# Local layers of a Macaron block: where the layer norm of the MLP is centred, scaled and shifted

**Profile.** The page is one execution under the profiler, slowest core; times in us unless marked ns, Lnnn a source line. Parts: engine busy times, 40 slices in busy tenths (PEclk is TensorE's granted clock), DMA queues, the critical chain, the costliest instruction groups (busy, mean ns, idle before and its releaser), DMA issues. The chain is left out here.

```text
span 2248.1 us, 46231 instructions
## 1 busy us (share of the span) xinstructions
PE 2058.4 (92%) x16800; PEld 1069.5 (48%) x16800; DVE 1640.5 (73%) x1913; ACT 1451.7 (65%) x3162; POOL 1002.0 (45%) x864
## 2 busy tenths in 40 slices
PE   6899999999999787999999999868999999999996
PEld 3555555555555342343434434335555555555553
DVE  4788888878888458666666666257787888888884
ACT  5777677767776441666666666647776776677773
POOL 3866667666666221000000000027666766666661
PEclk9999999999999896999999999899999999999998
DMA  3111111111110033010101010011111111111111
GB/s 109 27 24 23 23 23 41 33 31 24 28 24 21 11 99 104 23 34 33 43 24 44 27 40 23 1 38 27 27 23 22 25 42 29 34 23 23 23 24 45
DMA packets 55789, 75.51 MB, mean 34 GB/s; under 512 B 8813, under 2 KB 28097, under 8 KB 55653
## 3 DMA queue, kind: packets, MB, share of 16 engines
q1 hardware_dynamic: 55653, 73.68, 12.8%
HBM read 30.79 MB, written 8.39 MB: 17 GB/s over the span
## 5 line engine op out<-in xcount | busy, mean ns | idle before, releaser
L1265 DVE TENSOR_REDUCE nm<-psr 128x1 f32<-128x640 f32 (+6 forms) x352 | 353.1, 1027 | 140.8 <-PE psr L906 139.5
L1578 POOL TENSOR_TENSOR pr<-pr,psum_e 128x512 f32<-128x512 f32 x256 | 261.2, 1041 | 368.8 <-DVE psum_e L1049 368.5
L1591 POOL TENSOR_TENSOR t<-qkn,rope_n 128x512 f32<-128x512 f32 x256 | 396.2, 1568 | 49.7 <-DVE qkn L1071 49.7
L1437 ACT ACTIVATE pr<-ps,nmax 128x128 f32<-128x128 f32 x1024 | 277.5, 387 | 10.6 <-DVE nmax L1099 10.1
L1425 ACT ACTIVATE prT<-psr 128x512 f32<-128x512 f32 x256 | 139.9, 596 | 194.3 <-PE psr L749 193.3
L1514 ACT ACTIVATE y_in<-ps 128x512 f32<-128x512 f32 x308 | 177.6, 597 | 130.1 <-PE ps L929 109.2
L1597 POOL TENSOR_TENSOR t<-t 128x512 f32<-128x512 f32 x128 | 221.6, 1731 | 85.7 <-DVE t L1081 77.0
L690 PE MATMUL ps<-wqkv_s,hs 128*128 128x512 f32 x512 | 246.0, 603 | 14.6 <-DVE qkn L1071 6.0
L1614 POOL COPY gel<-y_att 128x256 f32<-128x256 f32 x16 | 6.3, 400 | 527.7 <-PE ps L942 527.6
L1514 ACT ACTIVATE t<-ps 128x512 f32<-128x512 f32 (+2 forms) x290 | 144.8, 529 | 114.3 <-PE ps L929 79.3
L1099 DVE TENSOR_REDUCE nmax<-ps 128x8 f32<-128x1024 f32 x128 | 155.9, 1218 | 72.0 <-PE ps L735 71.8
(11 more groups left out here) (180 smaller groups left out, 4196.8 us busy)
## 6 DMA issues: line engine op xcount, KB each, us to landing
vprev<-vown SPq DMA_DIRECT2D x260, 128.0 KB, 2.3
prT<-scratch_q SPq DMA_DIRECT2D x24, 144.0 KB
pr<-scratch_k SPq DMA_DIRECT2D x24, 144.0 KB
wqkv_s<-wqkv SPq DMA_DIRECT2D x4, 768.0 KB, 4.4
qkn<-scratch_q SPq DMA_DIRECT2D x20, 144.0 KB
vown<-scratch_k SPq DMA_DIRECT2D x20, 144.0 KB
oT<-scratch_q SPq DMA_DIRECT2D x20, 144.0 KB
qT<-scratch_k SPq DMA_DIRECT2D x20, 144.0 KB
```

What stands on the lines that cost most here:

```text
L1265: dve.tensor_reduce(nm[:, g % 2, heads[0]:heads[0] + len(heads), t], where[:, :, 0:(t + 1) * P] if 2 <= t < 4 else flat, axis=AX, op=ALU.m ...
L1437: last = act.activation(pr[:, u, j, :], ps_s[:, j // 4, (j % 4) * P:(j % 4 + 1) * P], ACT.Exp, bias=nmax[:, u, j:j + 1])
L1578: pool.tensor_tensor(half, half, psum_e[:, b % 2, 1, 4 * h:4 * h + 4].unsqueeze(2).broadcast_to([P, 4, P]), ALU.mult).then_inc(p_norm.sem, 1)
L1591: pool.tensor_tensor(dst, src, tab, ALU.mult).then_inc(t2_done.sem, 1)
```

**Starting point.**

| quantity | value |
|---|---|
| time, median of 3 runs | 2251.12 us (2249.19 to 2254.75) |
| time of the profiled execution | 2250.0 us |
| its span | 2248.1 us |
| granted TensorE clock, mean | 0.97 |
| TensorE matmul busy | 2058.4 us (92%) |
| VectorE busy | 1640.5 us (73%) |
| ScalarE busy | 1451.7 us (65%) |
| GpSimd busy | 1002.0 us (45%) |

**Reference program.**

```python
def _layer(x, wqkv, qs, ksc, wo, lg, lb, w1, b1, w2, b2):   # DIM 128, HID 341
    ...                                                     # local attention over windows of 64, 8 heads
    x = x + o @ wo
    h = shift_token(x)
    mu = h.mean(-1, keepdims=True)
    var = h.var(-1, keepdims=True)
    h = (h - mu) / jnp.sqrt(var + 1e-05) * lg + lb
    h = h @ w1 + b1
    a, g = jnp.split(h, 2, axis=-1)
    h = a * jax.nn.gelu(g, approximate=False)
    x = x + h @ w2 + b2
    return x
...
    for l in range(DEPTH):          # DEPTH = 2
        x = _layer(x, ...)
...
x = L0_attn_x                       # (4, 1024, 128)
x = x + 0.5 * _L0_ffn_ref(_layernorm(x, axis=-1), ...)
x = x + _L0_attn_ref(_layernorm(x, axis=-1), ...)
x = x + 0.5 * _L0_ffn_ref(_layernorm(x, axis=-1), ...)
```

**Patch.** The mean product multiplies the tokens by the centring matrix `cent` in place of `ones`, so that its result in PSUM is already centred. ScalarE squares it there. VectorE no longer subtracts a mean and no longer applies the norm's scale and shift: it multiplies the centred tokens in PSUM by `rstd` at the end of slot 3 of the same step, and the product is `hn`, the input of the MLP. The scale is multiplied into the rows of `w1` and the shift goes as `w1.T @ shift` into the MLP's biases. Both are done once, before the first norm, for both layers, and the results go to DRAM, from where each layer loads them. Because the mean's bank is now read until then, `FREED["mean"]` names `hn_done`. On VectorE the reciprocals of slot 1 and the third gated chunk change their places.

```diff
@@ banks
-                 "mean": hc_done, "var": lnv_done}
+                 "mean": hn_done, "var": lnv_done}
@@ sync
+            sp.dma_start(w1_raw, w1.rearrange("l p n -> p l n")).then_inc(fold_in, 16)
+            sp.dma_start(cols_p[:], cols.rearrange("l p c -> p l c")).then_inc(fold_in, 16)
...
-                sp.dma_start(w1_s[:], w1[l]).then_inc(w1_in, 16)
+                sp.dma_start(w1_s[:], scratch_w[l]).then_inc(w1_in, 16)
...
-                sp.dma_start(cols_s[:], cols[l]).then_inc(w2_in, 16)
+                sp.dma_start(cols_s[:], scratch_c[l]).then_inc(w2_in, 16)
...
             load_wo(0)
+            sp.wait_ge(fold_bias, 2)
+            sp.wait_ge(fold_done, DEPTH)
+            sp.dma_start(scratch_w.rearrange("l p n -> p l n"), w1_raw).then_inc(fold_out, 16)
+            sp.dma_start(scratch_c.rearrange("l p c -> p l c"), cols_p[:]).then_inc(fold_out, 16)
+            sp.wait_ge(fold_out, 32)
             load_mlp(0)
@@ tensor
-                        need(pe, hn_done, *tile2, 2)
+                        pe.wait_ge(w2_in, 48 * (tile2[0] + 1))
+                        need(pe, hn_done, *tile2, 1)
...
-                    pe.matmul(bank("mean", 0), ones[:], y_att[:, :, bass.ds(tile1[1] * P, P)], start=True, stop=True).then_inc(mean_ps.sem, 1)
+                    pe.matmul(bank("mean", 0), cent[:], y_att[:, :, bass.ds(tile1[1] * P, P)], start=True, stop=True).then_inc(mean_ps.sem, 1)
...
+            pe.wait_ge(fold_in, 32)
+            for l in range(DEPTH):
+                for h in range(2):
+                    for j in range(CH):
+                        at = (2 * l + h) * CH + j
+                        last = pe.matmul(psr[0:CHN[j], 3, at:at + 1], w1_raw[:, l, h * HID + j * P:h * HID + j * P + CHN[j]],
+                                         cols_p[:, l, 7:8], start=True, stop=True)
+            last.then_inc(fold_ps, 1)
             norm(0, xf, EVEN_FIRST, 4)
@@ vector
+            dve.wait_ge(fold_ps, 1)
+            for rows, j in ((slice(0, P), slice(0, 2)), (slice(0, CHN[2]), slice(2, 3))):
...
+                dve.tensor_tensor(bias, bias, more, ALU.add).then_inc(fold_bias, 1)
+            for l in range(DEPTH):
+                dve.tensor_scalar(w1_raw[:, l, :], w1_raw[:, l, :], cols_p[:, l, 6:7], None, ALU.mult).then_inc(fold_done, 1)
...
-                def centre():
...
-                    dve.tensor_tensor(hc[:].rearrange("p (b t) -> p b t", b=B), y_att[:, :, bass.ds(tile1[1] * P, P)],
-                                      bank("mean", 0).rearrange("p (b t) -> p b t", b=B), ALU.subtract).then_inc(hc_done.sem, 1)
-
-                def layer_norm():
...
-                    dve.tensor_tensor(hc[:], hc[:], rstd[:], ALU.mult).then_inc(hn_done.sem, 1)
...
-                    dve.tensor_scalar(hn[:], hc[:], cols_s[:, 6:7], cols_s[:, 7:8], ALU.mult,
-                                      ALU.add).then_inc(hn_done.sem, 1)
+                def scale_centred():
...
+                    need(dve, rstd_done, *tile1, 1)
+                    need(dve, a_ps, *tile1, 0)
+                    dve.tensor_tensor(hn[:], bank("mean", 0), rstd[:], ALU.mult).then_inc(hn_done.sem, 1)
 
                 for s in range(B):
-                    if s == 0:
-                        layer_norm()
...
                     if s < 2:
                         sum_exponentials(s)
+                    if s == 1:
+                        reciprocals(s)
...
-                    reciprocals(s)
+                    if s != 1:
+                        reciprocals(s)
...
-                    if s == 3:
-                        centre()
-                        if ahead is not None:
-                            stage(*ahead)
+                    if s == 3 and ahead is not None:
+                        stage(*ahead)
...
-                    if s == 1:
-                        gated(2)
...
                         rope_sum(s)
+                    if s == 1:
+                        gated(2)
+                    if s == 3:
+                        scale_centred()
@@ scalar
-                    need(act, hc_done, *tile1, 1)
-                    act.activation(hq[:], hc[:], ACT.Square).then_inc(hq_done.sem, 1)
+                    need(act, mean_ps, *tile1, 1)
+                    act.activation(hq[:], bank("mean", 0), ACT.Square).then_inc(hq_done.sem, 1)
```

More of the change, by code:

```diff
@@ L84, in program @@
         cent = sb("cent", [P, P])
+        cols_p = sb("cols_p", [P, DEPTH, 9])
         mask = sb("mask", [P, NT, P], BF16)
@@ L172, in program @@
         scratch_q = nc.dram_tensor("scratch_q", (HEADS, GD, 3, S), BF16, kind="Internal").ap()
+        scratch_w = nc.dram_tensor("scratch_w", (DEPTH, P, 2 * HID), F32, kind="Internal").ap()
+        scratch_c = nc.dram_tensor("scratch_c", (DEPTH, P, 9), F32, kind="Internal").ap()
         scratch_k = nc.dram_tensor("scratch_k", (HEADS, 3, GD, S), BF16, kind="Internal").ap()
@@ L206, in program @@
         mean_ps = one("mean_ps", 1)
-        hc_done = one("hc_done", 1)
         hq_done = one("hq_done", 1)
@@ L211, in program @@
         rstd_done = one("rstd_done", 1)
-        hn_done = one("hn_done", 2)
+        hn_done = one("hn_done", 1)
         g_ps = one("g_ps", CH)
@@ L228, in program @@
         ident_in = sem("ident_in")
+        fold_in = sem("fold_in")
+        fold_ps = sem("fold_ps")
+        fold_bias = sem("fold_bias")
+        fold_done = sem("fold_done")
+        fold_out = sem("fold_out")
         cent_done = sem("cent_done")
@@ L287, in program @@
             "vector": [v_sb[1], hs_ready, ss_red, qkn_done, t1_done, rot_done, max_done,
-                       esum_done, rsum_done, y1_done, hc_done, hn_done, glu_done, yo_done],
+                       esum_done, rsum_done, y1_done, hn_done, glu_done, yo_done],
             "scalar": [rn_log, rn_done, sq_done, qkt_sb, pt_sb, o2_sb, v_sb[0], v_sb[2], v_sb[3], exp_done, hq_done, lnv_done, rstd_done,
@@ L348, in centred_bank @@
             return (ps_qk, ps_s)[p % 4 // 2][:, p % 2, :]
+        w1_raw = gel[:].rearrange("p a b -> p (a b)")[:, 0:DEPTH * 2 * HID].rearrange("p (l n) -> p l n", l=DEPTH)
         EVEN_FIRST = list(range(0, BLOCKS, 2)) + list(range(1, BLOCKS, 2))
@@ L668, in norm @@
                 for p in range(BLOCKS):
+                    if k == 0 and p == 3:
+                        pe.wait_ge(fold_bias, 2)
                     spread(k, p)
@@ L1008, in _ @@
                 dve.tensor_copy(xT[:, :, i * P:(i + 1) * P], psr[:, i % 4, :].rearrange("p (b t) -> p b t", b=B)).then_inc(xt_odd, 1)
+            dve.wait_ge(fold_ps, 1)
+            for rows, j in ((slice(0, P), slice(0, 2)), (slice(0, CHN[2]), slice(2, 3))):
+                bias = cols_p[rows, :, 0:2 * CH].rearrange("p l (h j) -> p l h j", h=2)[:, :, :, j]
+                more = psr[rows, 3, 0:DEPTH * 2 * CH].rearrange("p (l h j) -> p l h j", l=DEPTH, h=2)[:, :, :, j]
+                dve.tensor_tensor(bias, bias, more, ALU.add).then_inc(fold_bias, 1)
+            for l in range(DEPTH):
+                dve.tensor_scalar(w1_raw[:, l, :], w1_raw[:, l, :], cols_p[:, l, 6:7], None, ALU.mult).then_inc(fold_done, 1)
             def norm(k, dst, order, skewed):
@@ L1153, in attention_out @@
                     last.then_inc(y1_done.sem, 1)
-                def centre():
+                def scale_centred():
                     if tile1 is None:
                         return
-                    need(dve, mean_ps, *tile1, 1)
-                    need(dve, y1_done, *tile1, 1)
-                    need(dve, hn_done, *tile1, 0)
-                    dve.tensor_tensor(hc[:].rearrange("p (b t) -> p b t", b=B), y_att[:, :, bass.ds(tile1[1] * P, P)],
-                                      bank("mean", 0).rearrange("p (b t) -> p b t", b=B), ALU.subtract).then_inc(hc_done.sem, 1)
-                def layer_norm():
[L1166 to L1169, removed]
-                    dve.tensor_tensor(hc[:], hc[:], rstd[:], ALU.mult).then_inc(hn_done.sem, 1)
-                    need(dve, hn_done, *tile2, 1)
-                    need(dve, a_ps, *tile2, 0)
-                    dve.wait_ge(w2_in, 48 * (tile2[0] + 1))
-                    dve.tensor_scalar(hn[:], hc[:], cols_s[:, 6:7], cols_s[:, 7:8], ALU.mult,
-                                      ALU.add).then_inc(hn_done.sem, 1)
+                    need(dve, rstd_done, *tile1, 1)
+                    need(dve, a_ps, *tile1, 0)
+                    dve.tensor_tensor(hn[:], bank("mean", 0), rstd[:], ALU.mult).then_inc(hn_done.sem, 1)
                 for s in range(B):
-                    if s == 0:
-                        layer_norm()
                     if s == 1:
@@ L1460, in deviation @@
                     need(act, lnv_done, *tile1, 1)
+                    need(act, hn_done, *tile1, 0)
                     act.activation(rstd[:], hq[:], ACT.Exp, scale=-0.5).then_inc(rstd_done.sem, 1)
```

**Estimate beforehand.** TensorE was taken to set the pace of the local layers, VectorE counting only where TensorE waits. The sum was 2251 - 18.8 (`hn` wait) - 3 (drains) + 3 (new waits) + 2 (prologue) = 2234 us, range 2221 to 2247.

**Effect.** The kernel now needs 1.7% less time.

The changed kernel takes 2213.2 us (median of 4 runs, 2210.1 to 2214.0), the kernel before 2251.7 us in the same comparison. The ratio is 0.983 with a 95% interval of 0.981 to 0.984: 38.5 us faster, well over twice the 17 us that were forecast.

The account below looks back on a forecast made before the run.

Parts of the forecast that it names:

- The full 18.8 us of waiting for `hn` are the gain: MLP's first product on TensorE: its idle time before `hn`, 18.8 us in all, was counted fully as gain.
- first reductions of the next step come about 2 us sooner: VectorE, start of the next step: earlier reductions should keep ScalarE and GpSimd from taking the gain back; no term.
- VectorE sheds 2.4 us a step: VectorE's norm work: operations of 1.69, 0.74 and 0.68 us go, one PSUM product of 0.7 us comes; about 2.4 us shed.
- 3 us at the drains, 3 us back as other waits: Two pipeline drains, norm's chain bare: 3 us gained; 3 us reappear as waits for ScalarE and GpSimd.
- The mean's bank just fits, 0 us: End of slot 3: product ends near 604.5, before the next step's first transposes, at 604.64 before; charged 0 us.
- the prediction's slower case: Mean's bank: product ends 1 us too late in each of 32 steps, near 2257 us; chance of slower 0.07.
- 2 us in the prologue: Prologue: the fold's twelve narrow products go ahead of the norm's first sums; charged 2 us.

**Why the prediction was right and wrong.**

**The direction was right, the size was not.** Forecast were 2234 us (2221 to 2247); measured were 2213.2 us against 2251.7 before, ratio 0.983 (0.981 to 0.984).

**The main cause.** A step takes one tile of 128 tokens of all four batches and has four slots, each from one projection's start on TensorE to the next; `hn` is the normalised input of the MLP. In the kernel before, VectorE began slot 0 of each step with two operations on the norm, up to the moment 5.49 us into the slot when it began to sum the exponentials of the softmax. That sum releases GpSimd's normalisation, and this releases TensorE's transposes of the probabilities; from the start of the sum to the end of the slot there are 5.96 us, which makes the measured 11.45. The change shortens the norm's work in front of the sum from 2.59 to 0.80 us (first norm operation to sum: 603.79 to 606.38 before, 590.98 to 591.78 after), the sum starts at 3.65 us, and the slot falls to 10.30 us, at which TensorE's own work and its earlier waits bind. Over the third to the fifteenth step of both passes, 26 in all, slot 0 gives 28.1 of the 35.2 us by which these steps are shorter. The order of work on VectorE (the reciprocals of slot 1 and the third gated chunk change places, the two swaps below) brings about 5 us. The proof is the changed kernel with two idle products put behind the one that makes `hn`: `hn` is as early as in the change (3.52 us), the MLP's product starts as early (5.16 us), only the sum starts late again (5.34 us). It takes 2246.3 us, so that 33.1 of the 38.5 us are gone. The opposite case, an early sum with a late `hn`, was not run. There the MLP's product would start at 5.62 us in place of 5.17, and an estimate from these two starts is 10.30 + 0.45 = 10.75 us for slot 0. So the early `hn` alone brings nothing, but the full gain probably needs both.

**"The full 18.8 us of waiting for `hn` are the gain."** This step failed, in a way that a list of waits invites. The wait was there (0.77 us in most steps) and it went, but it was not the last wait of its slot. With `hn` early and the sum late the kernel is only about 5 us faster than before (2246.3 against 2251.2 us beside it). Even these 5 us are not the wait's: the sum starts 0.15 us earlier than in the kernel before (5.34 and 5.49), which shortens slot 0 by 0.14 us, and slot 2 is shorter by the two swaps. The 0.77 us saved are spent again a little later at the transposes. What counted was what the prediction had only as a side effect: "first reductions of the next step come about 2 us sooner". It was given the task of keeping the gain, and no term of the sum. The sum of the exponentials came 1.84 us sooner, and slot 0 became 1.15 us shorter in most steps, 28.1 us over 26 steps.

**"VectorE sheds 2.4 us a step."** The mechanism was right: 0.68 us of centring in slot 3, and 1.79 us ahead of the sum. The first part was worth nothing by itself (slot 3 takes 9.15 us without it and 9.17 with it). The second was worth nearly all. That the product from PSUM takes 0.7 us was a good estimate (0.68 measured). Its value is not only that it is one operation in place of two: made from two SBUF tiles while GpSimd is at work it took 1.77 us, and with the centring on VectorE but the fold kept the kernel took 2223.2 us. So the fold with the two swaps brought some 29 us and the product from PSUM the last 10.

**"3 us at the drains, 3 us back as other waits."** The runs do not show the 3 us at the drains. From the start of a pass's last slot to the end of its last MLP product, the first pass takes 55.4 us in place of 58.0, and the second 59.3 in place of 58.7: 2.0 us less in all. The granted clock of these stretches went the same ways, from 0.85 to 0.91 in the first and from 0.91 to 0.86 in the second, so what the norm itself gave there stays open. New waits did appear, as 8.3 us in which the MLP's product waits for ScalarE to free its bank, but they were part of a slot that ended earlier anyhow.

**"The mean's bank just fits, 0 us."** Right for the change: `hn` is done at 591.66 us and the transposes start at 591.88, and TensorE waits 2.3 us in all for it. It was rightly named as the strongest way to lose: with one further product on VectorE in slot 3 the transposes waited for `hn` in 30 cases, 42.4 us in all, and the time rose to 2243.9 us. There 30.7 us came back. That this is near the 32 us of the prediction's slower case is luck: the case charged 1 us for 1 us of delay a step, while the transposes started 1.44 us later, which at that rate is 46 us. Slot 0 grew by only 0.85 us.

**"2 us in the prologue."** This was right within the noise: the first projection starts at 36.53 us in place of 35.27, and over all traces at 36.53 to 37.26 us with the fold and at 34.68 and 35.27 without it.

**The order on VectorE.** The prediction gave the two swaps in slot 1 no term. With them undone the changed kernel takes 2218.3 us, so they bring about 5 us; alone in the kernel before they bring nothing (ratio 1.000, 0.999 to 1.001). In both kernels they shorten slot 2 by 0.37 us and lengthen slot 1 by 0.29 us in most steps. Over the 26 steps this gives 4.4 us in the changed kernel (1130.4 to 1126.0). In the kernel before it gives 1.5 us (1161.3 to 1159.8), for there slot 2 took 13.8 us in place of 13.2 in three steps of the first pass; the first two steps of the two passes took 2.7 us more. Why these places were slower stays open.

**What to carry to other kernels.**

A wait's idle time is a bound on its own gap, not a forecast: follow the engine to the end of the stretch and ask which chain sets its last start, for removing an earlier wait only moves the time to the later one. Where one piece of work delays two chains (here `hn` and the softmax's sum), price each as its start plus what it still takes to the end of the stretch, set the pacing engine's own time beside them, and take the largest. A gap on an engine off the critical path isn't free room either; before putting work there, ask what its delay pushes into a neighbour's work and who holds a buffer meanwhile.

**What the runs showed of the hardware.**

In three cases a VectorE operation of 128x512 with two SBUF inputs, begun while one of GpSimd that reads SBUF was under way, ended only 0.55 or 0.56 us after that one's end. In the run with one product in slot 3, GpSimd's addition ends at 601.76 us and VectorE's rotary sum, which shows as started at 600.54, ends 0.55 us later, at 602.31: 1.77 us for what takes 0.69 when it starts just ahead of GpSimd. In the run with the centring on VectorE, GpSimd ends at 596.04 and `hn` at 596.60. In the kernel before, GpSimd ends at 604.95 and the product with `rstd` at 605.50. In the changed kernel, the same multiplication with one operand in PSUM took 0.68 us (590.98 to 591.66) in the middle of GpSimd's addition (590.41 to 592.20). The Trainium skill, page "SBUF — State Buffer", section "Who interferes with whom", states that a VectorE instruction with two SBUF inputs and a GpSimd instruction that reads SBUF shut each other out for the whole instruction, and that one with at most one SBUF input, outside the 2-port modes, does not contend; by that rule the four cases come out as measured, and the trace agrees. It works in both directions: in the kernel before, GpSimd's copy of `kT`, begun at 604.89 us while VectorE's product still ran to 605.50, took 0.87 us, and in the changed kernel, where that product is gone, it took 0.40. All 128 copies together fell from 64.5 to 51.2 us. These 13.3 us are part of the 58.6 us by which GpSimd is busy less (943.4 us in place of 1002.0, with the same 864 instructions). Its rotary products (396.2 to 368.1 us) and its additions (221.6 to 207.1 us) make up most of the rest; the additions fall by as much with the two swaps alone (to 207.3 us), and what shortened the products was not separated.
